# First layer of a two-layer hybrid: channels on partitions, streamed fp32r projections, output projection in fp32

## What was changed

The first layer is rewritten. The input weight is cut into 18 tiles of 128 output channels. The setup splits it into an fp32r high part and an fp32r remainder and writes both to DRAM; each block then loads the 18 tiles one after the other into three buffers. The normalised input is split likewise, and each tile is projected by three fp32r matmuls for each 128 input channels. z and y have channels on partitions: the decay of the carried state is applied to C, both contributions to y are summed in PSUM, and y needs no transpose ahead of the output projection, which stays plain fp32 and reads one of two buffers of y. The decay argument is one bf16 matmul for each group of four heads. The mean square comes from a sum on GpSimd and a two-column matmul. Convolution inputs have two buffers and a saved halo. A new table (`ORDER`, `FILL`) places the pieces; the output steps of a chunk run in the chunk after it.

```diff
-        win = sb("win", [P, KC, 2192])
+            win = sb0("win", [P, NW, KC * P])
+            winh = sb0("winh", [P, NW, KC * P], F32R)
...
+                    sp.wait_ge(win_hi, 2)
+                    sp.dma_start(wsplit[:, :, 0].rearrange("t p n -> p t n"), winh[:, :, :].bitcast(F32)).then_inc(ws_out, 16)
+                    sp.wait_ge(win_lo, 1)
+                    sp.dma_start(wsplit[:, :, 1].rearrange("t p n -> p t n"), win[:, :, :]).then_inc(ws_out, 16)
+                    sp.wait_ge(ws_out, 32)
...
+                    nc.gpsimd.tensor_tensor(win[:, :, :].bitcast(F32R), win[:, :, :], winh[:, :, :].bitcast(F32), ALU.subtract).then_inc(win_lo, 1)
...
+        FILL = {(0, "F1"): ["z0"], (0, "F2"): ["z1"], (0, "F3"): ["z2", "z3"], (0, "F4"): ["z4", "z5", "gn"], (0, "F5"): ["z6", "z7", "n0", "n1"],
+                (1, "F1"): ["n2", "n3"], (1, "F2"): ["b0"], (1, "F3"): ["b1", "b2"], (1, "F4"): ["b3", "dt"], (1, "F5"): ["x0", "dT"],
+                (2, "F1"): ["p1", "x1"], (2, "F2"): ["x2"], (2, "F3"): ["cs", "x3"], (2, "F4"): ["x4"], (2, "F5"): ["x5"],
+                (3, "F1"): ["x6"], (3, "F2"): ["t3"], (3, "F3"): ["x7"], (3, "F4"): ["x8"], (3, "F5"): ["xe", "r0", "r1"]}
+        ORDER = ["Oy", "e0", "x", "e1", "Ohi", "gb", "a0", "F1", "Oss", "Oout", "a1", "yo", "d0", "F2", "Ores", "a2", "d1", "F3", "a3", "d2", "F4", "d3", "st", "F5"]
...
-                            mm = nc.tensor.matmul(bank[:, :], win[:, k, DIN + d * P:DIN + (d + 1) * P], xn[:, p, k, :], start=(k == 0), stop=(k == KC - 1))
+                def project(bank, k, turns):
+
+                    s = k % RW
+                    pe.wait_ge(wt_in[s], 16 * (turns + k // RW + 1))
+                    for i in range(KC):
+                        q = slice(i * P, (i + 1) * P)
+                        nc.tensor.matmul(bank[:, :], wt[:, s, 0, q], xnh[:, i, :], start=(i == 0), stop=False)
+                        nc.tensor.matmul(bank[:, :], wt[:, s, 0, q], xnl[:, i, :], start=False, stop=False)
+                        mm = nc.tensor.matmul(bank[:, :], wt[:, s, 1, q], xnh[:, i, :], start=False, stop=(i == KC - 1))
+                    return mm
...
-                    nc.tensor.matmul(psArg[:, :], j, sel[:, g * 512:(g + 1) * 512], start=True, stop=False, skip_group_check=True)
-                    for h in range(4):
-                        mm = nc.tensor.matmul(psArg[:, h * P:(h + 1) * P], sel[:, (4 * g + h) * P:(4 * g + h + 1) * P], i, start=False, stop=True, skip_group_check=True)
+                        mm = nc.tensor.matmul(psArg[:, :], csN[0:51, p, tok], rhsA[0:51, c % 2, g * 512:(g + 1) * 512], start=True, stop=True)
...
-                        mm = nc.tensor.matmul(psY[:, hh * HD:(hh + 1) * HD], ms[:, g % 2, h * P:(h + 1) * P], xdt[:, hh * HD:(hh + 1) * HD], start=True, stop=True)
+                        q, u = hh // 2, hh % 2
+                        mm = nc.tensor.matmul(psY[u * HD:(u + 1) * HD, q * P:(q + 1) * P], xdt[:, hh * HD:(hh + 1) * HD], es[:, g % 2, h * P:(h + 1) * P],
+                                              start=False, stop=True, skip_group_check=True)
...
-                            mm = nc.tensor.transpose(psY[:, d * P:(d + 1) * P], yo[:, d * P:(d + 1) * P], ident[:, :])
...
-                            mm = nc.tensor.matmul(psM[:, :], yT[:, d, :], wc[:, d, :], start=(d == 0), stop=(d == DIN // P - 1))
+                            mm = nc.tensor.matmul(bank[:, :], yb[:, c % 2, d, :], wc[:, d, :], start=(d == 0), stop=(d == NZ - 1))
...
+                        dveA.inc(nc.vector.tensor_tensor(xnl[:, k, :], xnf[:, :], xnh[:, k, :].bitcast(F32), ALU.subtract), f"l{k}")
...
+                        dveA.inc(nc.vector.tensor_copy(halo[:, d, :], raw[:, d % 2, BLK:BLK + 3]), f"g{d}")
...
+                        for d in range(NZ):
+                            ins = nc.vector.scalar_tensor_tensor(yb[:, c % 2, d, :], xs[:, p, d, tok], dcol[:, d:d + 1], psY[:, d * P:(d + 1) * P], ALU.mult, ALU.add)
+                        dveO.inc(ins, f"y_{c}")
...
+                        dveO.inc(nc.vector.tensor_tensor(yb[:, c % 2], yb[:, c % 2], zs[:, :, tok], ALU.mult), f"yg_{c}")
```

More of the change, by code:

```diff
@@ L86, in first_layer @@
         abc = sb("abc", [P, CH, NH])
[L87 to L88 removed]
+        dtb = sb("dtb", [NH, 1])
+        dcol = sb("dcol", [P, NZ])
         nhalf = sb("nhalf", [P, 1])
[L90 removed]
+        rhsA = sb("rhsA", [64, 2, NH * P], BF16)
+        csN = sb("csN", [64, 2, BLK], BF16)
+        csT = sb("csT", [48, 2, BLK], BF16)
+        selq = sb("selq", [48, NZ * P], BF16)
         identb = sb("identb", [P, P], BF16)
         ident, tri, ones, gmat = consts["ident"], consts["tri"], consts["ones"], consts["gmat"]
[L95 removed]
+        ws_out = sem("ws_out")
+        spare = [sem(f"spare{i}") for i in range(4)]
+        wsplit = io["wsplit"]
         with ExitStack() as c0:
@@ L305, in first_layer @@
-        actB = Count(sem("act_b"), names(s0="th", s1="n0 e0", s2="n1 e1", s3="n2 e2", s4="n3 e3", s6="sq", s7="yT"))
-        poolB = Count(sem("pool_b"), names(s3="xw", s4="sdec t2", s6="yg", s7="ve r"))
-        xc_in = sem("xc_in")
+        DA, CSB, WD, E1, SS, QQ, MX = range(7)
+        R1, R2, D2, PP = MX, SS, QQ, DA
+        DTV, WEND = range(2)
+        dts = tha
+        A_ALL = (["gn"] + [f"n{c}" for c in range(CH)] + [f"b{k}" for k in range(KC)]
+                 + ["dt", "x0", "dT", "p1", "x1", "x2", "cs", "x3", "x4", "x5", "x6", "t3", "x7", "x8", "xe", "r0", "r1"])
@@ new lines, in first_layer, with runs, prior @@
+        bank_of = {u: i % 2 for i, u in enumerate(banks)}
+        PRO, FIRST, STEADY, LAST, END = range(5)
+        def runs(u, mode):
+            if u[0] == "z":
+                return mode != PRO
+            if u[0] == "o":
+                return mode != PRO and not (mode == FIRST and u == f"o{CH-1}")
+            return mode != LAST
+        def prior(u, mode):
+            same = [x for x in banks if bank_of[x] == bank_of[u]]
+            i = same.index(u)
+            if mode != END:
+                for x in reversed(same[:i]):
+                    if runs(x, mode):
+                        return x, False
+            if mode == PRO:
+                return None, False
+            for x in reversed(same):
+                if runs(x, LAST if mode == END else STEADY if mode != FIRST else PRO):
+                    return x, True
@@ new lines, in first_layer @@
+        per_chunk = lambda *xs: [f"{x}_{c}" for c in range(CH) for x in xs]
+        peA = Count(sem("pe_a"), [u for u in A_ALL if u in bank_of])
+        peZ = Count(sem("pe_z"), [f"z{d}" for d in range(NZ)])
+        peB = Count(sem("pe_b"), per_chunk("e0", "x", "e1", "gb", "a0", "a1", "yo", "d0", "a2", "d1", "a3", "d2", "d3", "st"))
+        peO = Count(sem("pe_o"), per_chunk("ss", "out"))
+        conv = lambda d: [f"h{d}", f"ca{d}", f"cb{d}", f"cc{d}", f"g{d}"] + ([f"s{d-1}"] if d else [])
@@ new lines, in first_layer @@
+        dveA = Count(sem("dve_a"), ["gn", "st0", "mv0", "st1", "mv1", "tn0", "st2", "mv2", "tn1", "st3", "mv3", "tn2", "tn3"] + [f"l{k}" for k in range(KC)]
+                     + conv(0) + ["dtu"] + sum((conv(d) for d in range(1, ND)), []) + ["sB", "sC", "sD"])
+        dveP = Count(sem("dve_p"), "mx d2 rc s q p15 p13 p11 p9 p7 p5 p3 p1 dt da csb w hi r1 mid r2 lo csT csN".split())
+        dveZ = Count(sem("dve_z"), [f"zs{d}" for d in range(NZ)])
+        dveB = Count(sem("dve_b"), per_chunk("xdt", "ce", "gm", "bt", "m0", "m1", "m2", "m3", "sa", "sb"))
@@ new lines, in first_layer @@
+        dveO = Count(sem("dve_o"), per_chunk("y", "yg", "rv", "o1", "o2"))
+        actA = Count(sem("act_a"), sum(([f"xf{k}", f"hi{k}"] for k in range(KC)), []) + ["dts"]
+                     + sum(([f"raw{d}", f"cv{d}"] + ([f"th{d-1}"] if d else []) for d in range(ND)), []) + [f"th{ND-1}"])
+        actP = Count(sem("act_p"), "abs e et0 et1 wend".split())
+        actZ = Count(sem("act_z"), [f"th{d}" for d in range(NZ)])
+        actB = Count(sem("act_b"), per_chunk("E0", "E1", "n0", "x0", "n1", "x1", "n2", "x2", "n3", "x3"))
@@ L308, in first_layer @@
+        actO = Count(sem("act_o"), per_chunk("sq"))
+        poolA = Count(sem("pool_a"), sum(([f"ve{c}", f"r{c}"] for c in range(CH)), []))
+        poolP = Count(sem("pool_p"), ["s0"])
+        poolB = Count(sem("pool_b"), per_chunk("xw", "dec"))
+        poolO = Count(sem("pool_o"), per_chunk("t4", "t2", "t1", "r"))
+        xc_in, csd_out = sem("xc_in"), sem("csd_out")
+        wt_in = [sem(f"wt_in{i}") for i in range(RW)]
+        rhs_in = [sem(f"rhs_in{i}") for i in range(2)]
         xres_in = [sem(f"xres_in{i}") for i in range(2)]
@@ L309, in first_layer, with prev @@
         t1_out = [sem(f"t1_out{i}") for i in range(2)]
-        after = {("s1", 0): [0], ("s2", 0): [1], ("s3", 0): [2], ("s4", 0): [3], ("s7", 0): [4, 5],
[3 rows of a table removed]
-        def walk(engine, stage_a, stage_p, stage_b, before=None):
```

(234 more changed lines are left out.)

652 lines of the change are left out of this document (280 added, 372 removed), and 3 rows, old and new, of the table after.

## The computation

```python
xn = (t - mu) * lax.rsqrt(var + EPS) * ln_w + ln_b
zxbcdt = jnp.einsum('blc,dc->bld', xn, in_proj_w)          # 512 -> 2192
z, xBC, dt = zxbcdt[..., :D_INNER], zxbcdt[..., D_INNER:D_INNER + D_XBC], zxbcdt[..., D_INNER + D_XBC:]
xBC = jax.nn.silu(depthwise_conv4(xBC) + conv1d_b)          # xh 1024, Bm 64, Cm 64
dt = jax.nn.softplus(dt + dt_bias)
def step(h, inp):                                           # 16 heads of 64 channels
    dA = jnp.exp(dtt * A)
    h = h * dA[..., None, None] + jnp.einsum('bh,bhp,bs->bhps', dtt, xt, Bt)
    y = jnp.einsum('bhps,bs->bhp', h, Ct)
    return (h, y)
y = ys + D[None, None, :, None] * xh
y = y * jax.nn.silu(z)
y = y * lax.rsqrt(jnp.mean(y * y, -1, keepdims=True) + EPS) * rms_w
out = jnp.einsum('bld,cd->blc', y, out_proj_w)              # then a 1x1 conv, batch norm, relu, residual
```

## The kernel as it stood

| | |
|---|---|
| time, median of 3 runs | 5610.46 us (5595.26 to 5613.7) |
| profiled execution, its own time | 5601.08 us |
| profiled execution, span of the trace | 5598.8 us |
| mean granted TensorE clock | 0.872 of full speed |
| TensorE matmuls (PE), busy | 4669.0 us, 83% |
| VectorE (DVE), busy | 2896.6 us, 52% |
| ScalarE (ACT), busy | 1518.0 us, 27% |
| GpSimd (POOL), busy | 1030.2 us, 18% |

### Profiler output for the unedited kernel

How to read it: one execution, slowest core, us unless ns; L and a number is a source line. 1 busy time by engine, 2 the same in 40 slices (tenths; PEclk the granted TensorE clock), 3 DMA queues, 4 the chain that set the end, 5 groups by cost and what they waited for, 6 DMA issues and landing times. The chain is left out here.

```text
span 5598.8 us, 56628 instructions
## 1 busy us (share of the span) xinstructions
PE 4669.0 (83%) x17432; PEld 2893.3 (52%) x17432; DVE 2896.6 (52%) x4672; ACT 1518.0 (27%) x2377; POOL 1030.2 (18%) x927
## 2 busy tenths in 40 slices
PE   3889898999989998899986877777777159999998
PEld 1444454444544554445543544555544147777776
DVE  4555555555565555555553544444444645445553
ACT  0223222222223222222222211111111024444443
POOL 1122222222222222222221000000000112222221
PEclk8899888898889888899886888888887579999999
DMA  5000000000000000000001011101101135545553
GB/s 210 4 19 20 23 19 12 19 19 20 12 20 19 23 20 12 20 19 19 12 15 70 8 45 45 45 31 41 45 37 47 36 101 145 149 140 157 157 151 83
DMA packets 112506, 292.59 MB, mean 52 GB/s; under 512 B 13608, under 2 KB 15304, under 8 KB 111376
## 3 DMA queue, kind: packets, MB, share of 16 engines
q1 hardware_dynamic: 93424, 240.44, 12.5%
q0 software_dynamic: 18768, 48.26, 4.1%
HBM read 219.44 MB, written 69.21 MB: 52 GB/s over the span
## 5 line engine op out<-in xcount | busy, mean ns | idle before, releaser
L474 PE MATMUL psA<-xn,win 128*128 128x512 f32 x1152 | 565.8, 638 | 0.0
L729 DVE SCALAR_TENSOR_TENSOR cv<-raw,cw,cv 128x512 f32<-128x512 f32 x432 | 373.4, 864 | 308.4 <-ACT cv L619 298.2
L581 PE MATMUL psM<-wc,yT 128*128 128x512 f32 x1024 | 453.3, 596 | 23.0 <-ACT yT L665 23.0
L504 PE MATMUL psX<-win,xn 128*128 128x512 f32 x1024 | 458.2, 601 | 14.1 <-DVE st L834 12.8
L497 PE MATMUL psY<-xdt,ms 128*128 128x64 f32 x2048 | 360.0, 340 | 110.4 <-DVE ms L748 108.5
L497 PEld LDWEIGHTS psY<-xdt,ms 128*128 128x128 f32 x2048 | 337.5, 252 | 220.4 <-DVE ms L748 142.6
L630 ACT ACTIVATE es<-psArg 128x512 f32<-128x512 f32 x256 | 152.9, 597 | 851.4 <-PE psArg L488 654.6
L474 PEld LDWEIGHTS psA<-xn,win 128*128 128x128 f32 x1152 | 224.0, 204 | 243.1 <-issue 237.5
L748 DVE TENSOR_TENSOR ms<-es,gm 128x512 f32<-128x512 f32 x256 | 317.4, 1250 | 36.6 <-PE psY L497 32.0
L581 PEld LDWEIGHTS psM<-wc,yT 128*128 128x128 f32 x1024 | 192.4, 191 | 257.1 <-issue 229.5
L504 PEld LDWEIGHTS psX<-win,xn 128*128 128x128 f32 x1024 | 190.8, 191 | 245.5 <-issue 224.3
(11 more groups left out here) (294 smaller groups left out, 8193.3 us busy)
## 6 DMA issues: line engine op xcount, KB each, us to landing
wdr<-in_w_down SPq DMA_DIRECT2D x176, 512.0 KB, 3.9
wur<-in_w_up SPq DMA_DIRECT2D x32, 682.5 KB, 5.4
rows<-xrow SPq DMA_DIRECT2D x64, 272.0 KB, 2.1
xres<-in_x_tok SPq DMA_DIRECT2D x66, 256.0 KB, 2.7
gx<-in_x_ch SPq DMA_DIRECT2D x8, 2048.0 KB, 14.5
xc<-in_x_ch SPq DMA_DIRECT2D x16, 1024.0 KB, 5.3
tokens<-xres SPq DMA_DIRECT2D x64, 256.0 KB, 2.0
tb<-tokens SPq DMA_DIRECT2D x16, 1024.0 KB, 5.8
```

Source lines behind the costliest of these rows:

```text
L474: mm = nc.tensor.matmul(bank[:, :], win[:, k, DIN + d * P:DIN + (d + 1) * P], xn[:, p, k, :], start=(k == 0), stop=(k == KC - 1))
L504: mm = nc.tensor.matmul(psX[:, j * 512:(j + 1) * 512], xn[:, p, k, c * P:(c + 1) * P], win[:, k, j * 512:(j + 1) * 512], start=(k == 0), s ...
L581: mm = nc.tensor.matmul(psM[:, :], yT[:, d, :], wc[:, d, :], start=(d == 0), stop=(d == DIN // P - 1))
L729: dveA.inc(nc.vector.scalar_tensor_tensor(cv[:, d % 2], raw[:, d, j:j + BLK], cw[:, d, j:j + 1], cv[:, d % 2], ALU.mult, ALU.add), f"c{x}{d}")
```

## Measured

New time over old: 1.0482, so slower.

The changed kernel takes 5877.58 us (median of 4, 5869.65 to 5882.58) against 5608.34 us: a ratio of 1.0482, 95% interval 1.0459 to 1.0506. It is slower by 269 us. The first layer's last store is issued behind a VectorE instruction at 3320.2 us, and at 3043.7 us before, so that 276.5 of the 282 us between the two profiled executions have come about by the end of this layer.

What follows compares the result with a forecast made beforehand. TensorE sets the pace, with VectorE close and limiting in the third chunk. A block takes 125 + 52 = 177 us, 17 less, 272 in all; 5610 - 272 + 35 gives about 5375 us, between 5190 and 5550.

Steps and rivals of the forecast that it cites:

- TensorE's work: First layer, per block: TensorE's busy time times clock falls from about 148 us to about 125 at full clock.
- The term that carried it: Projection tiles: twelve fp32r matmuls of 0.227 us take 2.7 us against 3.60 in fp32; seventeen tiles save 15 us per block.
- The smaller terms, for transposes and decay arguments: First layer: transposes of y go, 1.04 us in each of four chunks; smaller decay arguments save an estimated 3 us.
- Idle time and slow clock: TensorE in the first layer: 52 us per block of idle and slow clock on top of 125 us of work.
- the base: First layer before the change: taken as 3110 us, or 194 us per block.
- VectorE as the new limit: VectorE, busy 105 us per block, gains an estimated 12 and sets the pace in the third chunk, with five convolution tiles.
- The setup: Before the blocks: writing 9.4 MB of split weights takes 32 us, 35 with the splitting that isn't hidden.
- The other side: New order exposes VectorE, ScalarE, TensorE chains in short-filler chunks; half speed, 200 us blocks, about 5740 us; slower: chance 0.10.

## Review

### Why the prediction was wrong

Forecast were 5375 us, in the range of 5190 to 5550, and a chance of 0.86 for faster. Measured were 5878 us, against 5608 before.

**The main cause of the loss.** The new order places a two-column matmul for the mean square ahead of the output projection, and that matmul waits for a chain through VectorE, ScalarE and GpSimd. TensorE takes its instructions in order, so it stood still 14.9 us per block there, with 7 us of projection ready behind it, and the projection then took 8.8 to 10.0 us. With these two steps swapped and nothing else, the wait was gone (1.7 us in 1000, in place of 74.6), the projection behind it took 7.0 to 7.4 us, and the kernel took 5553 us: 324 us less than the changed kernel, and 54 less than the kernel before. With GpSimd's additions taken out and the order left as it was, the wait fell to 2.0 us per block, and the kernel took 5736 us in one run.

**TensorE's work: right.** Forecast was a fall from 148 us per block at full clock to 125; the windows give 144.4 and 121.1. The term that carried it, three fp32r matmuls of 0.227 us for each 128 input channels in place of a fp32 matmul, was read right: a tile took 2.8 us, forecast 2.7. The smaller terms, for transposes and decay arguments, were not measured one by one.

**Idle time and slow clock: the step that failed.** The prediction put 52 us of them on the 125, 6 more than the 46 it had for the kernel before, with the words that "much of the gain turns into waits". Measured were 77.7 us per block, and 35.5 before: 42 more, not 6. Of these 36 us of miss, 10.5 are the base. 194 us per block was a stretch of 3110 us over 16, up to 3200 us; but the layer's last store came at 3044 us, so that 156 us of the attention layer were counted with it, and the filling and emptying of the pipeline too. A steady block took 179.9 us. The other 26 are the waits: the 52 us were not worked out from the new order, and no chain was laid beside it. The diff's own table had the answer: behind `Oss`, the matmul of the mean square, stands `Oout`, the output projection, and only the short steps `e0` to `a0` and `F1`, which is one projection tile of 2.8 us or one or two transposes, lie between them and the step `Oy`, in which VectorE starts the chain.

**VectorE as the new limit: wrong.** The prediction had VectorE set the pace in the third chunk, with its five convolution tiles. In the third chunk of one block it was busy for 33.05 of 49.82 us, and over a steady block for 103.5 of 198.8 us, against 100.2 of 179.9 before: 3 us more where 12 were forecast. TensorE was busy for 37.88 us of that chunk, so no engine was near full there: the limit was the order.

**The setup: mis-sized, and of little weight.** 35 us were added for writing the split weights. The first transpose of the layer came at 123.8 us against 118.8, so it cost 5 us. The two writes, issued at 71.9 and 87.4 us, ran beside the rest of the setup. GpSimd's subtraction, 19.65 us, did so only in part: VectorE stood in a small copy until it was over (the last section shows the lines), and the statistics of x ended at 98.9 us in place of 85.7. VectorE's waits for TensorE behind them became shorter, which leaves the 5 us.

**The other side.** The prediction's way to a slower kernel, chains exposed by the new order with blocks of 200 us, was in the main the mechanism that happened, at 198.8 us; a slower kernel had been given a chance of 0.10. It named VectorE, ScalarE and TensorE, while the largest wait was for GpSimd, and its 5740 us was too low because of the base of 194.

The output projection in fp32 was not slow of itself: with useless matmuls run in the wait ahead of it, 19 of 30 projections took 7.11 us again, and none of 40 did without them. That kernel took 5815 us, 62 less than the changed one. What remains after the swap is some 40 us of idle time per block in smaller hand-overs; moving the normalisation's pieces, on top of the swap, took the time to 5499 us, though the same move without the swap cost 43 us (5921 us, one run), as the wait for the mean square grew to 26.7 us per block. That they all could be removed was not tried. The 5375 us of the forecast were reached by no kernel here.

### What to carry to other kernels

In an order that every engine walks in step, ask for each instruction on the bottleneck's queue what chain it waits for, and what that is ready stands behind it. A tiny instruction at the end of a chain through three engines belongs behind the large independent one, not in front. Cutting the bottleneck's work also shortens the pieces that can cover such chains (a projection tile went from 3.60 to 2.8 us), so a forecast of the new time needs the chains laid beside the new fillers, not the old share of idle time; and the period of a steady block should be read from the trace, not from a stage's rough length.

### What the runs showed of the hardware

VectorE was held up while GpSimd ran. The clearest place is the setup of the changed kernel, where GpSimd subtracts the high part of the weight:

```profile
67.74 19.65 POOL L163 TENSOR_TENSOR win<-win,winh 128x9216 fp32r<-128x9216 f32 x1 [11.74 <-ACT winh L183]
71.90 15.51 DVE L220 COPY cmv<-cmv 128x8 f32 x1
```

The copy of 8 columns takes 0.17 us elsewhere. Here it ends at 87.41 us, as the subtraction does (87.39). The statistics just ahead of it, 4.84 us, took no longer than elsewhere, though the subtraction had begun.

In the layer, the mask multiplication on VectorE, with both inputs in SBUF, took 0.69 us in the median of 256 and 2.06 us at most. In one chunk GpSimd multiplied a tile from 1136.41 to 1139.14 us and made its first addition of squares from 1139.11 to 1140.81. VectorE at the same time:

```profile
1137.64 2.06 DVE L941 TENSOR_TENSOR es<-es,gm 128x512 f32<-128x512 f32 x1
1139.62 1.22 DVE L898 COPY raw<-halo 128x3 f32<-128x3 f32 x1
```

The multiplication ends at 1139.70, 0.56 us after GpSimd's multiplication; the copy of 3 columns, 0.16 us elsewhere, ends at 1140.84, as GpSimd's addition does. All three look like an instruction held until GpSimd's was over. The Trainium skill, SBUF — State Buffer, section "Who interferes with whom", says that a VectorE instruction with two SBUF inputs contends with a GpSimd instruction that reads SBUF, over a port pair that is locked exclusively; the trace of the mask multiplication agrees. No run isolates what it cost the layer.

A group's busy time can mislead where matmuls are issued back to back: the experts' fp32r groups show 0.395 us busy for each instruction, but 44 instructions fill 10 us of a window, 0.227 each, since every record reaches from its start to its modelled end and the records overlap.
